# One first-layer chunk as three rounded matmuls, with earlier gathers and half of the tower moved forward

### What is the reference?

```python
e = stack([tbl_f[ids[:, f]] for f in range(32)], axis=1)     # (1024, 32, 32), f32

x0, prev = e, e
for W in (filter_0, filter_1):                               # (1, 1024, 128), (1, 4096, 128)
    z = einsum('bhd,bmd->bhmd', x0, prev).reshape(b, h * m, d)
    prev = relu(einsum('bpd,pn->bnd', z, W[0]))
    outs.append(prev)
z = concatenate(outs, axis=1).sum(axis=-1)                   # (1024, 256)

h = concatenate([z, dense_ctx], axis=1)                      # (1024, 272)
h = maximum(h @ W_top1 + b_top1, 0)                          # (1024, 512)
h = maximum(h @ W_top2 + b_top2, 0)                          # (1024, 256)
y = h @ W_top3                                               # (1024, 1)
```

### Which lines change?

- Of the four full-precision chunks of the first layer, chunk 0 is computed from tile 2 on as three rounded matmuls (low weights with high data, high with high, high with low). ScalarE writes the high part of z1 and GpSimd subtracts it to give the low part; the weights are split once, at the start. The chunks now run in the order 1, 2, 3, 0, and some steps of VectorE's work move.
- GpSimd issues 22 of the gathers of block 1 straight after those of block 0, and the other 10 one after each of the first 10 slots.
- The tower's first layer for rows 0 to 511 (`half` 0) is issued in the last two slots and ahead of the last transposition; then follow its second layer, the first and second layer of the other half, and the third layer of both. The banks of the tower are others.

```diff
@@ constants
+EARLY = 22
+SPLIT = 1
+LOW_POOL = 1
+SPLIT_FROM = 2
+TOP1_BANKS = (A_AT, A_AT + 1, R_BANK)
+TOP2_BANKS = (D_AT, D_AT + 1)
+Y_BANKS = (D_AT + 2, A_AT)
-L1_AT = {10: 0, 12: 1, 14: 2}
-L1_END = {0: 3, 2: 4}
+L1_AT = {10: 1, 12: 2, 14: 3}
+L1_END = {0: 0, 2: 4}
+L1_ORDER = (1, 2, 3, 0)
-Z1_AT = {0: 0, 2: 1, 8: 2, 10: 3, 12: 4}
+Z1_AT = {0: 0, 2: 1, 7: 2, 9: 3, 12: 4}
+HI_AT = {5: 0}
+LOW_AFTER = {2: 0}
-TURN_AT = 7
+TURN_AT = 10
@@ GpSimd
+            def z1_low(t, n):
+                pool.wait_ge(z1_hi_ready, SPLIT * (t - SPLIT_FROM) + n + 1)
+                nc.gpsimd.tensor_tensor(z1_lo[:, n, :], z1[:, n, :], z1_hi[:, n, :].bitcast(F32),
+                                        ALU.subtract).then_inc(z1_lo_pool, 1)
...
+            for f in range(EARLY):
+                gather(1, f)
             for g in range(SLOTS):
                 fold_products(g)
+                if g % D_TILE in LOW_AFTER and g // D_TILE + 2 < TILES:
+                    z1_low(g // D_TILE + 2, LOW_AFTER[g % D_TILE])
 
                 if g < BLOCK_SLOTS // 2:
-                    for f in (2 * g, 2 * g + 1):
-                        gather(1, f)
+                    if EARLY + g < FIELDS:
+                        gather(1, EARLY + g)
@@ ScalarE
+            nc.scalar.activation(w0_hi[:], w0_in[:, 0, 0:SPLIT, :], ACT.Copy).then_inc(w0_hi_ready, 1)
...
+            def z1_high(t, n):
+                act.wait_ge(z1_ready, Z1_OPS * t + n + 1)
+                if t > SPLIT_FROM:
+                    act.wait_ge(l1_chunks, SHIFTS * (t - 1) + L1_ORDER.index(n) + 1)
+                nc.scalar.activation(z1_hi[:, n, :], z1[:, n, :], ACT.Copy).then_inc(z1_hi_ready, 1)
...
+                    if step in HI_AT and t + 2 < TILES:
+                        z1_high(t + 2, HI_AT[step])
...
+            for o in range(4):
+                relu_t1(0, o)
             take_sum2(BLOCKS - 1)
...
+            relu_t2(0)
+            for o in range(4):
+                relu_t1(1, o)
+            relu_t2(1)
@@ VectorE
+            nc.vector.tensor_tensor(w0_lo[:], w0_sum[:, 0:SPLIT, :], w0_hi[:].bitcast(F32),
+                                    ALU.subtract).then_inc(w0_lo_ready, 1)
...
-                if t >= 1 and n < SHIFTS:
-                    dve.wait_ge(l1_chunks, SHIFTS * (t - 1) + n + 1)
+                if t > SPLIT_FROM and n < LOW_POOL:
+                    dve.wait_ge(z1_lo_pool, LOW_POOL * (t - SPLIT_FROM - 1) + n + 1)
+                elif t >= 1 and n < SHIFTS:
+                    dve.wait_ge(l1_chunks, SHIFTS * (t - 1) + L1_ORDER.index(n) + 1)
@@ TensorE
-                if n < SHIFTS:
+                first = n == L1_ORDER[0]
+                if n < SPLIT and t >= SPLIT_FROM:
+                    pe.wait_ge(z1_hi_ready, SPLIT * (t - SPLIT_FROM) + n + 1)
+                    nc.tensor.matmul(ps[:, L1_BANK, :], w0_lo[:, n, :], z1_hi[:, n, :], start=first, stop=False)
+                    nc.tensor.matmul(ps[:, L1_BANK, :], w0_hi[:, n, :], z1_hi[:, n, :], start=False, stop=False)
+                    pe.wait_ge(z1_lo_pool, LOW_POOL * (t - SPLIT_FROM) + n + 1)
+                    nc.tensor.matmul(ps[:, L1_BANK, :], w0_hi[:, n, :], z1_lo[:, n, :],
+                                     start=False, stop=False).then_inc(l1_chunks, 1)
+                elif n < SHIFTS:
...
+            def t1(half, o):
+
+                c, n = slice(half * COLS, (half + 1) * COLS), slice(o * P, (o + 1) * P)
+                if o == 0:
+                    pe.wait_ge(sum1_folded, BLOCKS * (half + 1))
+                    pe.wait_ge(s2_taken, BLOCKS // 2 * (half + 1))
+                if half == 0 and o == 0:
+                    pe.wait_ge(small_in, 16 * 5)
+                    pe.wait_ge(ctx_lo, 2)
+                    pe.wait_ge(a_taken, A_BANKS * SLOTS)
+                elif o >= len(TOP1_BANKS):
+                    pe.wait_ge(t_act, 6 * half + o - len(TOP1_BANKS) + 1)
+                to = ps[:, TOP1_BANKS[o % len(TOP1_BANKS)], :]
...
+                    if g >= SLOTS - A_LEAD and c == 3:
+                        t1(0, g - (SLOTS - A_LEAD))
+            t1(0, 2)
+            t1(0, 3)
             turn_sum2(BLOCKS - 1)
...
+            pe.wait_ge(merged, SLOTS)
+            t2(0)
+            for o in range(4):
+                t1(1, o)
+            t2(1)
+            t3(0)
+            t3(1)
```

More of the change, by code:

```diff
@@ L79, in build_dlrm @@
         z1 = sb("z1", [P, SHIFTS + 1, COLS], F32)
+        z1_hi = sb("z1_hi", [P, SPLIT, COLS], F32R)
+        z1_lo = sb("z1_lo", [P, SPLIT, COLS], F32R)
+        w0_hi = sb("w0_hi", [P, SPLIT, N1], F32R)
+        w0_lo = sb("w0_lo", [P, SPLIT, N1], F32R)
         half_hl = sb("half_hl", [P, COLS], F32R)
@@ L131, in build_dlrm @@
         r_ready = sem("r_ready")
+        z1_hi_ready = sem("z1_hi_ready")
+        z1_lo_pool = sem("z1_lo_pool")
         half_hi = sem("half_hi")
@@ L338, in _, with relu_t1, relu_t2 @@
                         place_r(t + 3)
-            take_sum2(BLOCKS - 1)
[L341 to L351, removed]
+            def relu_t1(half, o):
+                act.wait_ge(t_mm, 6 * half + o + 1)
+                nc.scalar.activation(hidden[half][:, o * COLS:(o + 1) * COLS], ps[:, TOP1_BANKS[o % len(TOP1_BANKS)], :],
+                                     ACT.Relu, bias=bias1[:, o:o + 1]).then_inc(t_act, 1)
+            def relu_t2(half):
+                for o in range(2):
+                    act.wait_ge(t_mm, 6 * half + 4 + o + 1)
+                    nc.scalar.activation(hidden2[half][:, o, :], ps[:, TOP2_BANKS[o], :],
+                                         ACT.Relu, bias=bias2[:, o:o + 1]).then_inc(t_act, 1)
+            act.wait_ge(small_in, 16 * 5)
+            for o in range(4):
+                relu_t1(0, o)
+            take_sum2(BLOCKS - 1)
+            relu_t2(0)
+            for o in range(4):
+                relu_t1(1, o)
+            relu_t2(1)
             for half in range(2):
                 act.wait_ge(t_mm, 12 + half + 1)
-                nc.scalar.activation(y[0:1, half * COLS:(half + 1) * COLS], ps[0:1, 4 + half, :],
+                nc.scalar.activation(y[0:1, half * COLS:(half + 1) * COLS], ps[0:1, Y_BANKS[half], :],
                                      ACT.Copy).then_inc(t_act, 1)
@@ L363, in _ @@
             nc.vector.tensor_tensor(w0_sum, w0_sum, w0_in[:, 1, :, :], ALU.add).then_inc(w0_ready, 1)
-            dve.wait_ge(w0_hi_ready, 1)
+            dve.wait_ge(w0_hi_ready, 2)
+            nc.vector.tensor_tensor(w0_lo[:], w0_sum[:, 0:SPLIT, :], w0_hi[:].bitcast(F32),
+                                    ALU.subtract).then_inc(w0_lo_ready, 1)
             nc.vector.scalar_tensor_tensor(w0_lhh[0:64, :], w0_lhh[0:64, :].bitcast(F32), mask[0:64, :],
@@ L495, in l1 @@
             def l1(t, n):
-                if n == 0:
+                if n == L1_ORDER[0]:
                     pe.wait_ge(w0_ready, 1)
@@ L501, in l1 @@
                         pe.wait_ge(s2_taken, block_of(t - 2))
-                if n < SHIFTS:
+                first = n == L1_ORDER[0]
[7 more added lines that the diff above has]
+                elif n < SHIFTS:
                     pe.wait_ge(z1_ready, Z1_OPS * t + n + 1)
                     nc.tensor.matmul(ps[:, L1_BANK, :], w0_in[:, 0, n, :], z1[:, n, :],
-                                     start=(n == 0), stop=False).then_inc(l1_chunks, 1)
+                                     start=first, stop=False).then_inc(l1_chunks, 1)
                 else:
@@ L530, in for_dve @@
                 product(g, A_BANKS + c, D_AT + n % D_RING).then_inc(yd_ready, 1)
+            def t1(half, o):
[10 more added lines that the diff above has]
+                to = ps[:, TOP1_BANKS[o % len(TOP1_BANKS)], :]
+                nc.tensor.matmul(to, wc_lhh[:, n], ctx_hhl[:, half, :], start=True, stop=False)
+                nc.tensor.matmul(to, t1_w[:, 0, n], sums[:, 0, c], start=False, stop=False)
+                nc.tensor.matmul(to, t1_w[:, 1, n], sums[:, 1, c], start=False, stop=True).then_inc(t_mm, 1)
             def turn_sum2(k):
@@ L536, in turn_sum2 @@
                 nc.tensor.transpose(s2_ps, sum2_rows[:, k % 2, :], eye[:]).then_inc(s2_turned, 1)
-            pe.wait_ge(w0_lo_ready, 1)
-            for n in range(Z1_OPS):
+            pe.wait_ge(w0_lo_ready, 2)
+            for n in (*L1_ORDER, SHIFTS):
                 l1(0, n)
@@ L559, in _, with t2, t3 @@
                         l1(t + 2, L1_AT[step])
+                    if g >= SLOTS - A_LEAD and c == 3:
+                        t1(0, g - (SLOTS - A_LEAD))
+            t1(0, 2)
+            t1(0, 3)
             turn_sum2(BLOCKS - 1)
[L562 to L575, removed]
+            def t2(half):
+                pe.wait_ge(t_act, 4 if half == 0 else 10)
                 for o in range(2):
                     for k in range(4):
-                        last = nc.tensor.matmul(ps[:, 2 * half + o, :], t2_w[:, k, o * P:(o + 1) * P],
```

(10 more changed lines are left out.)

### What did one profiled run look like?

One profiled execution on the slowest core, in us unless ns is written; L12 is line 12 of the kernel. 1 busy time (PEld: TensorE's weight loads), 2 busy tenths in 40 slices (PEclk: granted clock), 3 DMA queues, 4 the chain that ended last, 5 costly groups with the idle time before them and its releaser, 6 DMA issues.

```text
span 1761.3 us, 27261 instructions
## 1 busy us (share of the span) xinstructions
PE 1690.2 (96%) x6808; PEld 1278.6 (73%) x6808; DVE 1551.7 (88%) x5159; ACT 1270.4 (72%) x4315; POOL 1393.8 (79%) x1044
## 2 busy tenths in 40 slices
PE   0699999999999999999999999999999999999998
PEld 0376777777777777777777777777777777777773
DVE  0688999999999999999999999999999999999981
ACT  1477777777777777777777777777777777777772
POOL 7399988888888888888888888888888867766770
PEclk9999999999999999999999999999999999999999
DMA  4422221221222222122122212212221221222000
GB/s 112 160 64 64 82 62 61 81 78 46 81 81 62 61 81 80 44 81 81 60 63 81 78 46 81 81 58 65 82 78 45 81 79 54 64 79 75 2 1 1
DMA packets 84369, 119.47 MB, mean 68 GB/s; under 512 B 13201, under 2 KB 34321, under 8 KB 84082
## 3 DMA queue, kind: packets, MB, share of 16 engines
q1 hardware_dynamic: 75586, 112.73, 19.9%
q0 software_dynamic: 8192, 4.21, 1.7%
q10 hardware_dynamic: 432, 0.79, 0.1%
HBM read 109.29 MB, written 8.39 MB: 67 GB/s over the span
## 4 chain that ended last, share of the span: by engine, by line
PE 88%; POOL 8%; issue 2%; DVE 1%; DMA 1%; ACT 0%; ACTq 0%; POOLq 0%; SPq 0%; DVEq 0%
PE ps L516 25%; PE ps L515 25%; PE ps L514 25%; PE ps L504 12%; POOL emb L223 3%; POOL scaled L230 2%; POOL scaled L233 1%; PE ps L508 1%; PE ps L578 1%; POOL fold L238 1%; DVE acc L440 1%; PE ps L572 0%; PE ps L573 0%; DMA x_rep<-x_by_field 0%; ACT scaled L303 0%
## 5 line engine op out<-in xcount | busy, mean ns | idle before, releaser
L303 ACT ACTIVATE scaled<-ps,emb 128x128 f32<-128x128 f32 x4096 | 1171.0, 372 | 393.4 <-PE ps L516 388.1
L440 DVE SCALAR_TENSOR_TENSOR acc<-ps,emb,acc 128x128 f32<-128x128 f32 x3328 | 964.0, 343 | 57.1 <-PE ps L516 42.8
L514 PE MATMUL ps<-w_lo,p_hi 128*128 128x512 f32 x2048 | 904.4, 442 | 7.0 <-DVE acc L440 3.5
L516 PE MATMUL ps<-w_hi,p_lo 128*128 128x512 f32 x2048 | 804.7, 393 | 0.0
L515 PE MATMUL ps<-w_hi,p_hi 128*128 128x512 f32 x2048 | 803.0, 392 | 0.0
L230 POOL TENSOR_TENSOR scaled<-scaled 128x1024 f32<-128x1024 f32 x256 | 614.0, 2399 | 234.0 <-ACT scaled L303 232.8
L514 PEld LDWEIGHTS ps<-w_lo,p_hi 128*128 128x128 f32 x2048 | 385.7, 188 | 152.3 <-issue 61.8
L515 PEld LDWEIGHTS ps<-w_hi,p_hi 128*128 128x128 f32 x2048 | 385.1, 188 | 134.3 <-issue 59.7
L516 PEld LDWEIGHTS ps<-w_hi,p_lo 128*128 128x128 f32 x2048 | 384.6, 188 | 83.5
L233 POOL TENSOR_TENSOR scaled<-scaled 128x512 f32<-128x512 f32 x256 | 333.2, 1302 | 20.1
L504 PE MATMUL ps<-z,w_in 128*128 128x512 f32 x512 | 263.0, 597 | 58.3 <-DVE z L401 58.3
(11 more groups left out here) (42 smaller groups left out, 284.4 us busy)
## 6 DMA issues: line engine op xcount, KB each, us to landing
x_rep<-x_by_field SPq DMA_DIRECT2D x381, 256.0 KB, 3.8
x_by_field<-x_t SPq DMA_DIRECT2D x128, 64.0 KB
emb<-table,ids_sb POOLq DMA_INDIRECT x256, 2.4
scaled<-filt SPq DMA_DIRECT2D x1, 2048.0 KB, 12.1
t_w<-w_top SPq DMA_DIRECT2D x2, 512.0 KB
x_rep<-x_by_field ACTq DMA_DIRECT2D x3, 256.0 KB, 4.8
w_in<-filt SPq DMA_DIRECT2D x1, 384.0 KB, 3.5
w_in<-filt_t SPq DMA_DIRECT2D x1, 384.0 KB, 3.7
```

What stands on the lines that cost most here:

```text
L303: one = nc.scalar.activation(scaled[:, g % 3, H_BANK * c + j, :], ps[:, A_AT + n % A_RING, j * N2:(j + 1) * N2], ACT.Copy, scale=field_sca ...
L440: nc.vector.scalar_tensor_tensor(to, ps[:, D_AT + n % D_RING, j * N2:(j + 1) * N2], field_scalar(g, H_BANK * (A_BANKS + c) + j), before, A ...
L514: nc.tensor.matmul(to, p_hi[:, t % 2, cols], w1_lo[:, c, :], start=True, stop=False)
L516: return nc.tensor.matmul(to, p_lo[:, t % 2, cols], w1_hi[:, c, :], start=False, stop=True)
```

### What were the times without the change?

| what | value |
|---|---|
| median of 3 runs | 1762.6 us |
| the profiled execution's own time | 1763.09 us |
| its span | 1761.3 us |
| mean granted TensorE clock | 0.998 of full speed |
| TensorE matmul busy | 1690.2 us (96%) |
| VectorE busy | 1551.7 us (88%) |
| ScalarE busy | 1270.4 us (72%) |
| GpSimd busy | 1393.8 us (79%) |
| chain that ended last | PE 88%, POOL 8%, issue 2%, DVE 1%, DMA 1% |
| GpSimd add, 128x1024, 128x512, 128x256 | 2399, 1302, 738 ns |
| GpSimd gather, one | 969 ns |
| ScalarE copy of 128x512 (L283) | 619 ns |
| first fold of GpSimd starts | 71.43 us |
| last second-layer matmul ends in the chain | 1719.22 us |
| tower, first layer | 1723.18 to 1741.74 us |
| tower, second layer | 1741.74 to 1755.47 us |
| tower, third layer | 1755.47 to 1759.01 us |
| granted clock, 1720 to 1725, 1725 to 1730 us | 0.69, 0.63 |

### Did it help?

New time over old: 0.9878, so faster.

| what | before | after |
|---|---|---|
| median | 1762.66 us (4 runs) | 1741.12 us (4 runs, 1740.45 to 1741.25) |
| span of the profiled execution | 1761.3 us | 1739.2 us |
| TensorE matmul busy | 1690.2 us | 1673.5 us |
| VectorE, ScalarE busy | 1551.7, 1270.4 us | 1549.0, 1295.6 us |
| GpSimd busy | 1393.8 us (79%) | 1490.4 us (86%) |

The ratio is 0.9878 (95% interval 0.9861 to 0.9895): 21.5 us faster, against a forecast of 1740 us.

A forecast was written before the change was run, and what follows sets the result against it. The prediction took TensorE to bound the kernel over most of its span, with no idle time from 500 to 1000 us. Its terms, 10 + 5 + 7.5 = 22.5 us, gave 1740 us, range 1732 to 1749.

The forecast's parts named there:

- the term of the gathers: Until slot 16: 22 early gathers fit before the first fold at 71.4 us, where GpSimd is idle, taking back 5 us.
- that of the tower: Kernel end: early blocks use VectorE's shadow and the 3.05 us of idle time, clock need not fall; 7.5 us less.
- The shorter chunk: First layer, 62 tiles: three rounded matmuls take 0.69 us against a 0.87 us chunk; 11 us, counted as 10 us.
- That no other engine takes over: Steady span, 500 to 1000 us: work taken off TensorE shortens the span, as long as no other engine takes over.
- The fear that the added GpSimd and ScalarE steps make TensorE wait in each tile: Each tile: a 0.6 us wait would lose 37 us, ending near 1777 us; little sign seen, slower given 0.02.
- the deficit of matmuls: From 130 to 200 us: about 5 us lost; 76 matmuls from 150 to 170 us against 82 per 20 us when steady.
- The price of the low part on GpSimd: Each tile with the shorter chunk: 1.3 us of GpSimd work, beside TensorE.
- the layout of the new end: Tower laid out again from 1719.2 us: the end comes near 1753.5 us, called 7.5 us less.

### Why the forecast of 1740 us held

The kernel ended at 1741.12 us from 1762.66 us: 21.5 us faster, where 22.5 us were forecast. The main cause is that TensorE, which has no idle time in the steady stretch, has less to do there: one full-precision chunk of about 0.86 us became three rounded matmuls of 0.70 us together, in 62 of 64 tiles. With that chunk alone put back to full precision the kernel took 1750.77 us, so it carries 9.65 of the 21.5 us. The rest is in the main the early gathers, 6.2 us, and the rearranged tower, 5.4 us. That the sum came out within 1 us is in part luck: the term of the gathers was 1.2 us too low and that of the tower more than 1 us too high. The Trainium skill (FP8 and Floating Point Precision, TensorE Precision Notes) says that true FP32 takes four passes through the array. The trace comes near that: 0.86 us for a chunk against 0.23 us for a rounded matmul of the same size, 3.7 times as long.

**The shorter chunk, forecast 10 us: held, 9.65 us.** The forecast took 0.18 us a tile from the pitches and cut 11 to 10 us by judgement. The marks give 25.71 us a tile before and 25.55 us after, 0.16 us less, as the timeline after has it too: 0.86 us for the chunk against 0.70 us for the three. That no other engine takes over was right, and had room: with one of the three rounded matmuls left out as well, the kernel took 1726.52 us, another 14.6 us less, where 62 x 0.23 us are 14.3 us; VectorE was then busy 473.68 of 500 us. The forecast put GpSimd near 25 us of a tile; by its busy time, 457.77 of 500 us, it was 23.4 us. The fear that the added GpSimd and ScalarE steps make TensorE wait in each tile came to nothing.

**The early gathers, forecast 5 us: right in kind, mis-sized, and part of the picture missed.** The forecast said that GpSimd sets the pace until slot 16, because two gathers follow each fold, and read 5 us from the deficit of matmuls between 130 and 200 us. It also had the 22 early gathers end before the first fold at 71.4 us; they ended at 74.3 us, because one of them took 4.58 us, and the first fold began at 74.39 us. That cost nothing in this execution, but only just: the first fold was done at 78.94 us, and VectorE's first use of it waited for TensorE until 79.28 us. In the profiled execution with the chunk in full precision two more gathers were slow (1.42 and 1.45 us, each beside a subtraction of VectorE), the fold came last, and VectorE used it at 80.09 us. Without the shorter chunk, early gathers are worth 1756.95 - 1750.77 = 6.2 us. The deficit was read too small, because it was counted against the 82 matmuls that 20 us of the steady stretch hold. With the gathers early and the chunk in full precision, TensorE ran 84, 85, 85, 82 and 82 matmuls in the five windows of 20 us from 110 to 210 us, and the kernel before 83, 76, 76, 77 and 80. That is 26 matmuls, or 6.3 us at the steady pace.

What the forecast missed is that the shorter chunk puts 1.28 us of GpSimd work in each tile into that same stretch. With the gathers late and the chunk short the kernel took 1753.65 us, 12.5 us above the kernel after, and the short chunk then gained only 1756.95 - 1753.65 = 3.3 us instead of 9.65. GpSimd worked back to back there, 6.96 us a slot and 8.22 us with a low part, against 6.39 us that TensorE needs. When the gathers stayed late but the chunk was shortened only from tile 6 on, so that no low part fell into slots with two gathers, the kernel took 1747.24 us and 6.4 us came back; 4.8 us of them lie in those slots by the traces, and the rest ahead of the first. So the two parts are worth 15.8 us together (1756.95 - 1741.12), and neither 9.65 nor 3.3 us is the value of the chunk by itself. The forecast's terms for the two, added up, came near because the change has both: 9.65 us for the chunk once the gathers are early, and 6.2 us for the gathers as long as the chunk is long.

The price of the low part on GpSimd was read rightly: 1.29 us for 512 elements from two inputs, where VectorE's 512-element low part of the second layer took 0.68 us. The Trainium skill (GPSIMD Engine Reference, Elementwise — side-by-side cycle accounting) gives a two-input add of 2048 fp32 elements as 1.96 times slower on GpSimd than on VectorE. The trace's 1.29 against 0.68 us for 512 elements is 1.9 times, near it, though VectorE's operation reads the matmul banks.

**The tower, forecast 7.5 us: right in kind, 6.2 us of span.** From the last mark to the end the kernel before takes 79.0 us, the kernel after 72.8 us. With both other parts undone the medians give 5.4 us. The term that was mis-sized is the layout of the new end. The forecast put the end at 1753.5 us, 34.3 us behind the last product, and called that 7.5 us less; from 1761.3 us it is 7.8. The kernel after needs 35.4 us behind its last product (the kernel before 42.1 us), and that product ends 37.4 us after the mark of tile 63 instead of 36.9 us, since the block placed among the last products is not free. Together these are the 1.6 us between 7.8 and 6.2. New in that end, and not named in the forecast, are two waits of TensorE for ScalarE's activation ahead of the second layers, 1.6 us with the issue around them. The two second layers also take 14.2 us in place of 13.7.

The 6.2 us have two main sources. Before, TensorE sat idle for 3.05 us at 1719 us, and the granted clock was then 0.69 and 0.63 over ten microseconds; the first two blocks of the tower took 4.2 and 2.7 us, the others 1.96 us. With that idle time filled by 13 useless matmuls, and nothing else changed, the kernel took 1759.54 us against 1762.37 us, and the clock stayed at 1.00. So 2.8 us is the clock. The rest, 3.4 us, is what remains of the 4.0 us between the last product and the tower (idle time, last transposition and its copy) and of one block that now runs ahead of the last products (1.96 us), less the new waits, the longer second layers and the later last product. The Trainium skill (TensorE: Matmul & The Clock Gate, What's actually happening) has only two levels, 1.2 and 2.4 GHz. A granted clock of 0.63 in a window of 5 us is by it a mean over both. The trace agrees: the later blocks take about half the time of the slowest, 1.96 against 4.2 us.

**The order of steps**, which the forecast gave nothing: with both other parts undone the kernel took 1756.95 us, 5.4 us under before, no more than the tower's 6.2 us of span explains, and 25.71 us a tile, as before. Nothing shows an effect of the order.

What was not tried is the tower with its blocks moved behind the last product, so how much the place among the last slots gives, beside the full clock, is only read from the chain of waits and not shown by a run.

### What carries over to other kernels?

Where TensorE has no idle time over a long stretch, a full-precision matmul written as three rounded ones is worth its difference in pitch per tile (0.16 us here), as long as the engine that makes the low part has the time in every stage, not on average. Lay out the engine that takes new work stage by stage: 1.3 us a tile on GpSimd was free where GpSimd had slack, and cost its full length in the four tiles in which, without the early gathers, GpSimd set the pace. Two parts that use the same engine have no price of their own; measure all four combinations. And a short idle time of TensorE ahead of a dense stage can cost about as much again in clock, so look at the granted clock in the windows behind it.

### What did the runs show of the hardware?

- After 3.05 us of idle time at 1719 us, with 18 matmuls in the 6.7 us ahead of it where 29 fit at their pitch of 0.23 us, the granted clock was 0.69 and 0.63 in the next two windows of 5 us. With matmuls in that time it was 1.00, and the kernel ended 2.8 us earlier though TensorE did more.
- Three rounded matmuls of 128x512 took 0.70 us, a full-precision one about 0.86 us: a rounded matmul costs slightly over a quarter of it, so three are not a quarter cheaper but 0.16 us.
- GpSimd and VectorE hold each other up. The 22 early gathers come every 1.25 us, but one takes 4.58 us, while VectorE subtracts two tensors of 128x4096 in on-chip memory. The two lines are from the timelines of GpSimd and of VectorE of the kernel after:

```profile
47.23 4.58 POOL L239 DMA_INDIRECT emb<-table,ids_sb  x1 [0.30 <-issue]
```

```profile
46.62 4.37 DVE L425 TENSOR_TENSOR w_lo<-scaled,w_hi 128x4096 fp32r<-128x4096 f32 x1
```

  The gather ends 0.82 us after the subtraction. The other two traces with early gathers have the same: the gather that starts 0.6 to 0.7 us into that subtraction takes 4.58 us with the chunk in full precision, and 4.50 us with one rounded matmul left out. Shorter subtractions of VectorE (0.69 us, 64 partitions, 512 elements) do it as well: in these two traces three gathers that start during one take 1.42, 1.45 and 1.16 us, and each ends 0.82 us after it. A gather that starts 0.14 us before such a subtraction takes its usual 0.95 us.

  It works in the other direction too: in the kernel before one of VectorE's low parts (64 partitions, 512 elements, median 0.69 us) took 2.46 us, beside GpSimd's 128x1024 add (timelines of VectorE and of GpSimd):

```profile
71.90 2.46 DVE L407 TENSOR_TENSOR half_hl<-z,half_hl 64x512 fp32r<-64x512 f32 x1 [2.45 <-ACT half_hl L289]
```

```profile
71.43 2.37 POOL L230 TENSOR_TENSOR scaled<-scaled 128x1024 f32<-128x1024 f32 x1 [27.77 <-ACT scaled L303]
```

  All five traces with late gathers have that pair, the add ahead by 0.47 us and 2.45 or 2.46 us for the low part. In the three with early gathers GpSimd is still at its gathers when that low part runs, and the low part takes 0.69 us. The Trainium skill (SBUF — State Buffer, SBUF: two separate sides) says that a VectorE instruction with two SBUF inputs and a GpSimd instruction that reads SBUF share a pair of ports, which the first to start holds for its whole length. The low part beside the add agrees: it ends 0.6 us after the add. So do the slow gathers, if a gather counts as such an instruction.
